# The order of the calls in a software-pipelined two-layer transformer kernel: three engine queues rearranged

## The chip, the cores and the metric

The kernel runs on one core of a Trainium2 chip. A core has a matrix engine (TensorE, PE in the rows; its weight loads are PEld), VectorE (DVE), ScalarE (ACT), GpSimd (POOL) and SyncE (SP), which here issues all data transfers. Each engine works through its own list of instructions in order, and engines meet only at semaphores. The metric is the device time of one execution in microseconds (us), as the median of some runs.

## The reference

For 32 sequences of 256 tokens with 128 features, four blocks follow one another, each on a normalised input and with a residual sum:

```
x = x + attn0(layernorm(x))   # 16 heads of 8, causal softmax, biases
x = x + moe(layernorm(x))     # 8 experts of 128, silu(gate) * up, weighed by a routing rule
x = x + attn1(layernorm(x))   # scores with a slope per head; p = ((s/(|s|+1) + 1)/2)**power, normalised by its sum
x = x + ffn(layernorm(x))     # 352 hidden; inputs, weights and the hidden layer rounded to 4-bit floats in blocks of 16
```

The routing rule takes weights exp(-dist/0.1) for experts inside a zone, and the two nearest experts where none is inside.

## The kernel before, in words

The sequences are software-pipelined. Every engine runs the same function `body(i, par)` for i from -3 to 35; an unrolled start and end stand around a loop of two bodies. One body holds, at the same time, stages of seven sequences: `nn` = i+2 (queries and keys of attention 0 are made), `nx` = i+1 (its row maxima), `a0` = i (attention 0), `f0` = i-1 (the experts), `a1` = i-2 (attention 1), `t1` = i-3 (the end of attention 1, then the gate of the last block), `f1` = i-4 (the rest of the last block). A call for a sequence outside 0..31 is skipped.

Nothing plans the order: it is the order in which each engine's `body` writes its calls. An engine that meets a wait holds back all that is written behind it. What bears on the change:

- `scores0` and `scores1` (L503, L506) write the scores of a pair of heads into one of two score banks, `sc0` and `sc1`. Attention 1 uses them in turn: `a1_abs`, then `a1_rcp` (a logarithm, L815, and an exponential, L817) on ACT, then `g_pair` on DVE (L1126), which sets the score bank free; `scores1` of pair p waits for `g_pair` of pair p-2 (pair 1 waits for `combine`). `square` (ACT, L822) and a mask (POOL, L1421) follow, and `values` (L543) multiplies by V; `g_pair` from pair 4 on needs a buffer that `values(a1, 0)` frees.
- The bank `mm_b` passes from call to call. `make_v("a0", nx)` (L457) writes it and waits, in its first line, for `x_ready[1]` of sequence a0, that is for DVE's `residual("a0", a0)` (L1153), which has read the output of `project` (L570) from it.
- `residual` is followed by `norm(1, a0)` on DVE (L1053 to L1057), `apply_norm` on POOL (L1400 to L1407), `turn_x(1)` and `route` on PE (L437, L576), and `route_exp` on ACT (L839). On POOL, the masks of pairs 1 and 2 stand behind that `apply_norm`.
- `max_pair` on PE (L473 to L479) and `read_max` on DVE (L1095) take turns on the bank `max_scores`; `turn_max` (L488) and `copy_max` (ACT, L797) end them, and `f1_gate` (L611) waits for the latter. `f1_turn` (L629) is copied by `f1_copy_hT` (ACT, L853 and L854), and its second half waits for the copy of the first.
- In body -1 alone, DVE rounds the weights of the last block (`quantise_weights`) and PE turns them (`turn_fp4_weights`); PE then waits until DVE has copied them (`setup_done`).
- `rest` and `split` on DVE (L1065 to L1080) cut queries and keys into parts, which SP sends to DRAM and back.

Of the kernel before, what the change touches and what calls it, by code (L numbers as in the profile page):

```python
# [70 lines left out]
def build(nc, B, x, wq0, wk0, wv0, bq0, bk0, bv0, wo0, bo0, wg, wu, wd, wr, temp,  # L71
          wq1, wk1, wv1, wo1, slopes, power, fg, fu, fd, out):
    ctx = ExitStack()
    with ctx:
# [135 lines left out]
        at = {}  # L210
# [189 lines left out]
        def _(pe):  # L400
# [239 lines left out]
            def body(i, par):  # L640
# [18 lines left out]
                if active(t1):  # L659
                    values("a1", t1, 3)  # L660
                if isinstance(i, int) and i == -1:
                    turn_fp4_weights()
                if active(a0):
                    scores0(a0, par, 1)
                if active(a1):
                    make_v("a1", a1, par)
                if active(f0):
                    ups(f0, 1)
                if active(t1):
                    turn_out("a1", t1)  # L670
                if active(a0):
                    scores0(a0, par, 2)
                if active(f0):
                    ups(f0, 2)
# [6 lines left out]
                if active(f0):  # L681
                    ups(f0, 3)
                if active(a0):
# [6 lines left out]
                if active(f0):  # L690
                    downs(f0, 0)
                if active(a0):
# [3 lines left out]
                if active(nx):  # L696
                    max_pair(nx, odd, 0)
# [8 lines left out]
                if active(a0):  # L706
                    values("a0", a0, 2)
                    values("a0", a0, 3)
                if active(f0):
                    downs(f0, 3)  # L710
                if active(a1):
# [5 lines left out]
                if active(a0):  # L717
                    turn_normalised("a0", a0)
                    project("a0", a0)
                if active(nx):  # L720
                    max_pair(nx, odd, 2)
                if active(a1):
                    scores1(a1, par, 3)
                if active(nx):
                    make_v("a0", nx, odd)
                if active(a1):
                    scores1(a1, par, 4)
                if active(nx):
                    max_pair(nx, odd, 3)
# [6 lines left out]
                if active(a1):  # L736
                    scores1(a1, par, 5)
# [20 lines left out]
                if active(f1):  # L758
                    f1_turn(f1, 1)
# [779 lines left out]
```

## Time and profile before

| | us |
|---|---|
| median of 3 runs | 1988.17 (1987.51 to 1990.83) |
| the profiled execution | 1988.28 |
| its span, first to last instruction | 1986.5 |

| engine | PE | PE weight loads | DVE | ACT | POOL |
|---|---|---|---|---|---|
| busy us | 1625.8 | 978.1 | 1438.9 | 1385.1 | 762.5 |
| share | 82% | 49% | 72% | 70% | 38% |

The mean granted TensorE clock is 0.816 of full speed. A bracket at the end of a row of the timeline tells how long the engine sat idle before it and what it waited for. A busy share is an average over stages with different limits. The body that starts at 1017.06 us stands for the others in most of the rows below.

### The profile page before, as it was taken

The page shows a single profiled execution, that of the slowest core. Times are in us where ns is not written, and L with a number is a line of the kernel's source. Part 1 is how long each engine was busy: PE and PEld are TensorE (multiplying, and loading weights), DVE is VectorE, ACT ScalarE, POOL GpSimd, SP SyncE. Part 2 cuts the span into 40 slices and gives each one's busy share as a digit, 9 for nine tenths or more (in the row PEclk, how much of TensorE's full clock was granted, in tenths as well). Part 3 has the DMA queues.
Part 4 walks back from the last instruction along what each step waited for, and adds up shares of the span by engine and source line. Part 5 has one row for each costly group of instructions (what it writes and reads, how often), then busy time and mean ns, then how long its engine had stood idle before and what let it go on. Part 6 is the DMA issues. An engine that isn't in the chain of part 4 may idle for free. (4 is left out here: it accounts for less than half of the span.)

```text
span 1986.5 us, 40320 instructions
## 1 busy us (share of the span) xinstructions
PE 1625.8 (82%) x12813; PEld 978.1 (49%) x12813; DVE 1438.9 (72%) x3615; ACT 1385.1 (70%) x2059; POOL 762.5 (38%) x1008
## 2 busy tenths in 40 slices
PE   0267889898998889888998889889999889888644
PEld 0135455555555555555555555555555555555422
DVE  5545678778778877877778787877877877776644
ACT  1034777777777877777777877877777787777662
POOL 1013344444344344444344434444434443334311
PEclk9978777888878877888888877888888877788766
DMA  2112121222222211222212222122212222111100
GB/s 63 47 35 81 64 63 61 75 76 64 65 68 74 62 64 51 74 74 71 62 64 75 69 64 64 53 74 75 66 62 70 75 64 62 50 49 49 49 27 9
DMA packets 106087, 122.30 MB, mean 62 GB/s; under 512 B 19940, under 2 KB 89220, under 8 KB 101928
## 3 DMA queue, kind: packets, MB, share of 16 engines
q1 hardware_dynamic: 106024, 121.52, 19.6%
q8 instruction: 32, 0.52, 0.1%
q14 instruction: 31, 0.25, 0.0%
HBM read 90.79 MB, written 29.62 MB: 61 GB/s over the span
## 5 line engine op out<-in xcount | busy, mean ns | idle before, releaser
L802 ACT ACTIVATE work<-sc 128x768 f32<-128x768 f32 x256 | 207.5, 811 | 213.1 <-PE sc L506 211.7
L1095 DVE TENSOR_REDUCE mx<-max_scores 128x6 f32<-128x768 f32 x256 | 244.5, 955 | 135.5 <-PE max_scores L479 130.2
L1443 POOL TENSOR_TENSOR work<-work,wts_all 128x512 f32<-128x512 f32 x128 | 221.4, 1740 | 291.2 <-DVE work L1218 277.1
L1421 POOL TENSOR_SCALAR_AFFINE_SELECT work<-work 128x512 f32<-128x512 f32 x256 | 164.2, 647 | 349.8 <-ACT work L822 346.2
L809 ACT ACTIVATE work<-sc,mhalf 128x768 f32<-128x768 f32 x256 | 228.2, 891 | 94.8 <-PE sc L506 92.9
L1126 DVE SCALAR_TENSOR_TENSOR work<-sc,work 128x768 f32<-128x768 f32 x256 | 242.7, 952 | 63.3 <-ACT work L817 38.4
L543 PE MATMUL ot<-work,V_a 128*32 128x256 f32 (+1 forms) x4096 | 256.2, 382 | 0.8 <-POOL work L1421 0.8
L503 PE MATMUL sc<-QS_a,KS_a 64*128 64x256 bf16 x1024 | 160.7, 311 | 113.3 <-DVE work L1126 83.7
L817 ACT ACTIVATE work<-work 128x768 f32<-128x768 f32 x256 | 215.8, 843 | 8.1
L815 ACT ACTIVATE work<-work 128x768 f32<-128x768 f32 x256 | 215.9, 844 | 1.1
L822 ACT ACTIVATE work<-work 128x768 f32<-128x768 f32 x256 | 210.4, 834 | 0.3 <-DVE work L1126 0.2
L1400 POOL TENSOR_SCALAR veps<-mv 128x2 f32<-128x2 f32 x128 | 25.5, 199 | 479.9 <-DVE mv L1057 478.8
L543 PEld LDWEIGHTS ot<-work,V_a 128*32 128x32 f32 x4096 | 120.6, 122 | 115.9 <-issue 76.4
L473 PE MATMUL max_scores<-causal,identb 128*128 128x256 bf16 x512 | 132.5, 353 | 39.9 <-DVE mx L1095 37.0
L503 PEld LDWEIGHTS sc<-QS_a,KS_a 64*128 64x128 bf16 x1024 | 50.4, 95 | 226.8 <-DVE work L1126 124.7
L604 PE MATMUL sc<-Wd,work 128*128 128x128 f32 x1024 | 148.4, 288 | 0.4 <-DVE work L1218 0.4
L594 PE MATMUL sc<-xT,Wu 128*128 128x256 f32 x512 | 141.6, 399 | 1.3 <-ACT work L848 1.0
L604 PEld LDWEIGHTS sc<-Wd,work 128*128 128x128 f32 x1024 | 124.3, 192 | 21.6 <-issue 20.9
L584 PE MATMUL sc<-xT,Wg 128*128 128x256 f32 x512 | 126.5, 392 | 2.1 <-DVE work L1126 2.1
L506 PE MATMUL sc<-QS_a,KS_a 64*128 64x128 bf16 x1024 | 126.0, 243 | 0.0
L1218 DVE TENSOR_TENSOR work<-sc,work 128x512 f32<-128x512 f32 x128 | 87.5, 685 | 47.5 <-PE sc L594 47.5
L1407 POOL TENSOR_SCALAR xh<-x_a,mv,rstd 128x128 f32<-128x128 f32 x128 | 107.1, 842 | 16.1 <-POOL rstd L1402 16.1
(184 smaller groups left out, 3301.8 us busy)
## 6 DMA issues: line engine op xcount, KB each, us to landing
wts_all<-wts_dram SPq DMA_DIRECT2D x32, 1024.0 KB, 4.9
parts_a<-qkp_a SPq DMA_DIRECT2D x128, 192.0 KB, 2.1
QS_a<-parts_a SPq DMA_DIRECT2D x128, 96.0 KB
KS_a<-parts_a SPq DMA_DIRECT2D x128, 96.0 KB
QS_a<-parts_a SPq DMA_DIRECT2D x128, 64.0 KB
KS_a<-parts_a SPq DMA_DIRECT2D x128, 64.0 KB
x_in<-in_x SPq DMA_DIRECT2D x32, 128.0 KB, 2.1
QS_a<-parts_a SPq DMA_DIRECT2D x128, 32.0 KB
```

What stands on the lines that cost most here:

```text
L503: mm(o[:, j, 0:T], k[j][:, 0:P], q[j][:], start=not masked, stop=not masked, skip_group_check=True, tile_position=(HALF * j, 0))
L543: last = mm(o[:, 0:cols], V[a][:, t, h, :], src, start=g % 2 == 0 and t == 0, stop=g % 2 == 1 and t == 1, tile_position=(0, c), skip_group ...
L604: last = mm(SC[0][:, t, 0:D], hg[:, e, t * P:(t + 1) * P], Wd[:, e, :], start=e == 0, stop=e == E - 1)
L802: A(PT["a0"][p % RING0][:], SC[1][:, :, 0:BLK], ACT.Exp, scale=DH ** -0.5).then_inc(at["a0", "p_exp"], 1)
L809: A(r, SC[(p + 1) % 2][:, :, 0:BLK], ACT.Abs, bias=mhalf[:, 0:1]).then_inc(s_abs, 1)
L815: A(r, r, ACT.Ln, bias=1.0).then_inc(s_log, 1)
L817: A(r, r, ACT.Exp, scale=-1.0).then_inc(s_rcp, 1)
L822: A(z, z, ACT.Square).then_inc(s_gg, 1)
L1095: V_.tensor_reduce(mx3[:, 2 * p:2 * p + 2, :], MX[:, :, 0:BLK].rearrange("p j (b k) -> p j b k", k=P), AX.X, ALU.max).then_inc(s_max_read, 1)
L1126: V_.scalar_tensor_tensor(PT["a1"][p % RING1][:], SC[(p + 1) % 2][:, :, 0:BLK], 0.5, rcp[p % RRING][:], ALU.max, ALU.mult).then_inc(s_g, 1)
L1421: return G.affine_select(out=z, in_=z, compare_op=ALU.is_ge, fill=fill, base=0, pattern=[[0, 2], [0, 2], [1, P]], channel_multiplier=-1)
L1443: G.tensor_tensor(z, z, wts_all[:, :, 2 * u:2 * u + 2].rearrange("p t e -> p e t"), ALU.mult).then_inc(s_weighed, 1)
```

## The change

The calls of `body` are written in another order on PE, ACT and DVE. SP issues the same transfers in the same order, and POOL runs the same instructions in the same order: its part gains a function `split` that nothing calls. No operation, buffer or wait is added or taken away. A cut diff (`act`, `dve`, `pe` mark the engine in the first line of a piece; the `if active(...)` lines around calls are left in):

```diff
@@ pe body
+                if isinstance(i, int) and i == -1:
+                    turn_fp4_weights()
                 if active(a1):
                     make_qk("a1", a1, par)
...
                     ups(f0, 0)
+                if active(t1):
+                    values("a1", t1, 3)
+                if active(f0):
+                    ups(f0, 1)
+                if active(a1):
+                    make_v("a1", a1, par)
                 if active(nn):
                     make_qk("a0", nn, par)
...
                 if active(a0):
                     values("a0", a0, 2)
+                if active(f0):
+                    downs(f0, 3)
+                if active(a0):
                     values("a0", a0, 3)
-                if active(f0):
-                    downs(f0, 3)
+                if active(nx):
+                    max_pair(nx, odd, 2)
...
                     turn_normalised("a0", a0)
+                if active(a1):
+                    scores1(a1, par, 3)
+                if active(a0):
                     project("a0", a0)
...
+                if active(a1):
+                    scores1(a1, par, 5)
                 if active(a0):
                     turn_x(1, a0, MB)
...
+                if active(a0):
+                    route(a0)
                 if active(nx):
                     max_pair(nx, odd, 7)
-                if active(a0):
-                    route(a0)
+                if active(f1):
+                    f1_turn(f1, 0)
                 if active(a1):
                     scores1(a1, par, 7)
                 if active(f1):
-                    f1_turn(f1, 0)
+                    f1_turn(f1, 1)
                 if active(nx):
                     turn_max(nx)
                 if active(a1):
                     values("a1", a1, 1)
-                if active(f1):
-                    f1_turn(f1, 1)
@@ act body
                     square(a1, 0)
+                    a1_rcp(a1, 1)
                     a1_abs(a1, 2)
                 if active(a0):
                     copy_onT("a0", a0)
                 if active(a1):
-                    a1_rcp(a1, 1)
                     a1_rcp(a1, 2)
...
                     a1_abs(a1, 5)
+                    square(a1, 3)
                 if active(a0):
                     copy_xT(1, a0, MB)
                 if active(a1):
                     a1_rcp(a1, 5)
+                if active(a0):
+                    route_exp(a0)
+                if active(a1):
+                    square(a1, 4)
                     a1_abs(a1, 6)
-                    square(a1, 3)
-                if active(a0):
-                    route_exp(a0)
-                if active(a1):
                     a1_abs(a1, 7)
-                    square(a1, 4)
@@ dve body
+                if active(nn):
+                    split("a0", nn, 1)
                 if active(f1):
                     f1_quant_h(f1, 9)
...
                     read_max(nx, 0)
                 if active(nn):
-                    split("a0", nn, 1)
+                    split("a0", nn, 2)
...
                     f1_quant_x(t1, 8)
+                if active(a1):
+                    g_pair(a1, 1)
+                if active(nx):
+                    read_max(nx, 2)
+                if active(a1):
+                    g_pair(a1, 2)
                 if active(a0):
                     residual("a0", a0, par)
```

DVE in the loop, first body, before. `L973` is a step of a rounding, `L1153` the residual sum of attention 0, `L1126` is `g_pair` (of pair 1 on `sc0`, of pair 2 on `sc1`), `L1095` is `read_max`, `L1053` starts `norm(1)`:

```order
L973 TENSOR_TENSOR qv<-qv,qm 128x256
L1153 TENSOR_TENSOR x_a0<-mm_b,xb_0 128x256
L1124 REGISTER_ALU
L1126 SCALAR_TENSOR_TENSOR work<-sc0,work 128x768
L1092 REGISTER_ALU
L1095 TENSOR_REDUCE mx3<-max_scores 128x6
L1124 REGISTER_ALU
L1126 SCALAR_TENSOR_TENSOR work<-sc1,work 128x768
```

The same place of DVE in the changed kernel:

```order
L973 TENSOR_TENSOR qv<-qv,qm 128x256
L1124 REGISTER_ALU
L1126 SCALAR_TENSOR_TENSOR work<-sc0,work 128x768
L1092 REGISTER_ALU
L1095 TENSOR_REDUCE mx3<-max_scores 128x6
L1124 REGISTER_ALU
L1126 SCALAR_TENSOR_TENSOR work<-sc1,work 128x768
L1153 TENSOR_TENSOR x_a0<-mm_b,xb_0 128x256
```

The residual sum moved from ahead of both `g_pair` calls and the `read_max` between them to behind them.

PE at the same stage, before. `L564` and `L570` are `turn_normalised` and `project` of attention 0, `L473` to `L479` a `max_pair`, `L503` and `L506` a `scores1`, `L457` is `make_v`:

```order
L564 MATMUL mm_b<-ident,on_a0 128x128 x2
L570 MATMUL mm_b<-wo0_sb,onT_a0 128x128 x2
L467 REGISTER_ALU
L473 MATMUL max_scores<-causal,identb 128x2x128 x2
L476 MATMUL max_scores<-KS_a0_1,QS_a0_1 128x128 x2
L479 MATMUL max_scores<-KS_a0_1,QS_a0_1 128x256 x2
L527 REGISTER_ALU
L503 MATMUL sc0<-QS_a1_0,KS_a1_0 128x256 x2
L506 MATMUL sc0<-QS_a1_0,KS_a1_0 128x128 x2
L457 MATMUL mm_b<-wv0_sb,x0T_1 128x128 x2
```

The same place of PE in the changed kernel:

```order
L564 MATMUL mm_b<-ident,on_a0 128x128 x2
L527 REGISTER_ALU
L503 MATMUL sc0<-QS_a1_0,KS_a1_0 128x256 x2
L506 MATMUL sc0<-QS_a1_0,KS_a1_0 128x128 x2
L570 MATMUL mm_b<-wo0_sb,onT_a0 128x128 x2
L457 MATMUL mm_b<-wv0_sb,x0T_1 128x128 x2
L467 REGISTER_ALU
L473 MATMUL max_scores<-causal,identb 128x2x128 x2
L476 MATMUL max_scores<-KS_a0_1,QS_a0_1 128x128 x2
L479 MATMUL max_scores<-KS_a0_1,QS_a0_1 128x256 x2
```

`scores1` of pair 3 now stands ahead of `project`, and `make_v` right behind it, with a `max_pair` behind that; `max_pair` 2 has gone further up.

PE in body -1, before. `L437` turns the normalised input of sequence 1, `L445` to `L447` make its queries and keys, `L413` and `L416` turn the rounded weights:

```order
L437 MATMUL max_scores<-ident,xh0 128x128 x2
L445 MATMUL max_scores<-x0T_1,wq0_sb 128x128
L446 MATMUL max_scores<-x0T_1,wq0_sb 128x128
L447 MATMUL max_scores<-x0T_1,wk0_sb 128x256
L413 MATMUL sc0<-ident,fgu 128x88 x4
L413 MATMUL sc1<-ident,fgu 128x88 x4
L416 MATMUL ot<-ident,fdn 128x128 x2
L416 MATMUL ot<-ident,fdn 96x128
```

PE in body -1 of the changed kernel:

```order
L413 MATMUL sc0<-ident,fgu 128x88 x4
L413 MATMUL sc1<-ident,fgu 128x88 x4
L416 MATMUL ot<-ident,fdn 128x128 x2
L416 MATMUL ot<-ident,fdn 96x128
L437 MATMUL max_scores<-ident,xh0 128x128 x2
L445 MATMUL max_scores<-x0T_1,wq0_sb 128x128
L446 MATMUL max_scores<-x0T_1,wq0_sb 128x128
L447 MATMUL max_scores<-x0T_1,wk0_sb 128x256
```

The weights now go first, and sequence 1 after them.

## Rows read from the trace of the kernel before

**Rows 1.** The page, section 1: busy us (share) xinstructions, all engines.
```profile
PE 1625.8 (82%) x12813; PEld 978.1 (49%) x12813; DVE 1438.9 (72%) x3615; ACT 1385.1 (70%) x2059; POOL 762.5 (38%) x1008
```

**Rows 2.** Windows of two bodies: us, busy of PE, PEld, DVE, ACT, POOL, PEclk, DMA.
```profile
1017.06:1072.14 55.08, 48.84 (x402) 29.80 (x401) 43.79 (x110) 42.78 (x64) 23.62 (x31) 0.85 0.20 65
...
1182.40:1238.93 56.53, 51.58 (x402) 30.95 (x402) 43.69 (x110) 42.78 (x64) 23.73 (x31) 0.79 0.23 68
```

**Rows 3.** Windows, PE alone: us, busy (x), granted clock, DMA share, GB/s.
```profile
1012.40:1046.30 33.90, 31.23 (x288) 1.00 0.24 78
1046.50:1056.60 10.10, 8.76 (x56) 0.50 0.29 94
1056.80:1060.00 3.20, 2.22 (x24) 1.00 0.00 0
1060.30:1066.80 6.50, 5.46 (x29) 0.50 0.01 4
```

**Rows 4.** Timeline of PE, 1047 to 1070 us: start, duration, instruction, [idle before].
```profile
1047.17 0.40 PE L503 MATMUL sc<-QS_a,KS_a 64*128 64x256 bf16 x2 [1.60 <-DVE work L1126]
...
1047.60 1.22 PE L457 MATMUL mm_b<-wv_sb,x0T 128*128 128x128 f32 x4
...
1051.43 0.61 PE L473 MATMUL max_scores<-causal,identb 128*128 128x256 bf16 x2 [0.34 <-DVE mx L1095]
...
1052.70 0.69 PE L437 MATMUL mm_b<-ident,xh 128*128 128x128 f32 x2 [0.22 <-POOL xh L1407]
...
1054.72 1.51 PE L543 MATMUL ot<-work,V_a 128*32 128x256 f32 x16
...
1061.85 1.51 PE L543 MATMUL ot<-work,V_a 128*32 128x256 f32 x16
...
1063.99 2.56 PE L611 MATMUL max_scores<-WguT,xT 128*128 128x352 f32 x4
...
1069.77 0.86 PE L543 MATMUL ot<-work,V_a 128*32 128x256 f32 x16
```

**Rows 5.** Timeline of DVE, 1045 to 1057 us.
```profile
1045.83 0.42 DVE L1153 TENSOR_TENSOR x_a<-mm_b,xb 128x256 f32<-128x256 f32 x1
1046.17 0.95 DVE L1126 SCALAR_TENSOR_TENSOR work<-sc,work 128x768 f32<-128x768 f32 x1
...
1047.89 0.95 DVE L1126 SCALAR_TENSOR_TENSOR work<-sc,work 128x768 f32<-128x768 f32 x1
1048.76 0.48 DVE L1053 BATCH_NORM_STATS2 stats<-x_a 128x6 f32<-128x128 f32 x2
...
1056.30 0.96 DVE L1126 SCALAR_TENSOR_TENSOR work<-sc,work 128x768 f32<-128x768 f32 x1 [0.51 <-PE ot L543]
```

**Rows 6.** Timeline of ACT, 1046 to 1064 us.
```profile
1046.70 0.84 ACT L817 ACTIVATE work<-work 128x768 f32<-128x768 f32 x1
...
1055.90 0.84 ACT L817 ACTIVATE work<-work 128x768 f32<-128x768 f32 x1
1057.69 0.90 ACT L809 ACTIVATE work<-sc,mhalf 128x768 f32<-128x768 f32 x1 [0.95 <-PE sc L506]
1058.49 0.83 ACT L822 ACTIVATE work<-work 128x768 f32<-128x768 f32 x1
...
1061.23 0.36 ACT L853 COPY hqT<-mm_b 128x256 f32<-128x256 f32 x1
...
1063.27 0.35 ACT L797 COPY mT<-max_scores 48x256 bf16<-48x256 bf16 x1
```

**Rows 7.** Timeline of POOL, the masks of pairs 1 and 2.
```profile
1053.29 1.24 POOL L1421 TENSOR_SCALAR_AFFINE_SELECT work<-work 128x512 f32<-128x512 f32 x2
```

**Rows 8.** Timeline of PE in the start, body -1.
```profile
68.27 0.69 PE L437 MATMUL max_scores<-ident,xh 128*128 128x128 f32 x2 [31.03 <-POOL xh L1407]
...
84.82 0.59 PE L473 MATMUL max_scores<-causal,identb 128*128 128x256 bf16 x2 [2.67 <-DVE y L1043]
```

**Rows 9.** Timeline of ACT in the start, body -1.
```profile
71.91 0.47 ACT L791 ACTIVATE qkp_a<-max_scores,bk 128x256 bf16<-128x256 f32 x1
```

More of the change, by code:

```diff
@@ L656, in body @@
                     ups(f0, 0)
+                if active(t1):
[4 more added lines that the diff above has]
+                    make_v("a1", a1, par)
                 if active(nn):
                     make_qk("a0", nn, par)
[L659 to L662, printed above, removed]
                 if active(a0):
                     scores0(a0, par, 1)
-                if active(a1):
-                    make_v("a1", a1, par)
-                if active(f0):
-                    ups(f0, 1)
                 if active(t1):
                     turn_out("a1", t1)
+                if active(f0):
+                    ups(f0, 2)
                 if active(a0):
@@ L673, in body @@
                 if active(f0):
-                    ups(f0, 2)
+                    ups(f0, 3)
                 if active(a0):
@@ L691, in body @@
                     downs(f0, 0)
+                if active(nx):
+                    max_pair(nx, odd, 0)
                 if active(a0):
@@ L707, in body @@
                     values("a0", a0, 2)
-                    values("a0", a0, 3)
                 if active(f0):
                     downs(f0, 3)
+                if active(a0):
+                    values("a0", a0, 3)
+                if active(nx):
+                    max_pair(nx, odd, 2)
                 if active(a1):
@@ L718, in body @@
                     turn_normalised("a0", a0)
+                if active(a1):
+                    scores1(a1, par, 3)
+                if active(a0):
                     project("a0", a0)
                 if active(nx):
[L721 to L724, printed above, removed]
                     make_v("a0", nx, odd)
+                    max_pair(nx, odd, 3)
                 if active(a1):
                     scores1(a1, par, 4)
-                if active(nx):
-                    max_pair(nx, odd, 3)
                 if active(t1):
@@ L875, in body @@
                 if active(a0):
+                    exp_pair(a0, 2)
                     exp_pair(a0, 3)
@@ L1257, in body @@
                 odd = 1 - par
+                if isinstance(i, int) and i == -1:
+                    quantise_weights()
                 if active(f1):
@@ L1268, in body @@
                     split("a1", a1, 1)
+                if active(f1):
+                    f1_quant_h(f1, 5)
+                if active(a1):
                     split("a1", a1, 2)
@@ L1275, in body @@
                     f1_quant_h(f1, 7)
+                if active(f0):
+                    hidden(f0, 1)
                 if active(a1):
                     copy_v("a1", a1)
-                if isinstance(i, int) and i == -1:
-                    quantise_weights()
                 if active(t1):
@@ L1282, in body @@
                 if active(f0):
-                    hidden(f0, 1)
+                    hidden(f0, 2)
                 if active(f1):
@@ L1286, in body @@
                 if active(f0):
-                    hidden(f0, 2)
                     hidden(f0, 3)
@@ L1292, in body @@
                     rest("a0", nn)
+                if active(t1):
+                    norm(3, t1)
+                if active(nn):
+                    split("a0", nn, 1)
                 if active(f1):
                     f1_quant_h(f1, 9)
-                if active(t1):
-                    norm(3, t1)
                 if active(nx):
@@ L1310, in body @@
                 if active(t1):
-                    f1_quant_x(t1, 4)
+                    f1_quant_x(t1, 2)
+                    f1_quant_x(t1, 3)
                 if active(a1):
                     g_pair(a1, 0)
+                if active(t1):
+                    f1_quant_x(t1, 4)
+                    f1_quant_x(t1, 5)
+                    f1_quant_x(t1, 6)
                 if active(a0):
@@ L1316, in body @@
                 if active(t1):
-                    f1_quant_x(t1, 5)
-                if active(nn):
-                    split("a0", nn, 2)
-                if active(t1):
-                    f1_quant_x(t1, 6)
                     f1_quant_x(t1, 7)
@@ L1326, in body @@
                     f1_quant_x(t1, 8)
-                if active(a0):
-                    residual("a0", a0, par)
                 if active(a1):
@@ L1335, in body @@
                 if active(a0):
+                    residual("a0", a0, par)
                     norm(1, a0)
@@ L1415, in add_bias, with split @@
                 G.tensor_tensor(xb[par][:], X[0][:], bo[:, None, :].to_broadcast([P, TT, D]), ALU.add).then_inc(xb_ready, 1)
+            def split(a, n):
+                pool.wait_ge(at[a, "rest_ready"], count(n))
+                pool.wait_ge(at[a, "parts_kept"], 16 * count(n - 1, 2))
+                settle(pool)
+                G.tensor_copy(qkp[a][:, 1], qkr[a][:]).then_inc(at[a, "split_step"], 1)
+                pool.wait_ge(at[a, "split_step"], count(n))
+                G.tensor_tensor(qkp[a][:, 2], qkr[a][:], qkp[a][:, 1], ALU.subtract).then_inc(at[a, "parts_ready"], 1)
             def mask(z, fill):
```

18 lines of the change are left out of this document (3 added, 15 removed).

## The prediction, made before the changed kernel ran

> **What bounds the kernel now.** I read the busy shares first. PE has 82%, DVE 72%, ACT 70% [rows 1], so no engine is full and the average decides nothing. Windows of one body each come next: the bodies shown take 55.08 to 56.53 us, four in a row take 221.9 us in all (1017.06 to 1238.93), 55.5 us each, and PE's busy time in one grows as its granted clock sinks from 0.85 to 0.79, while DVE and ACT work the same 43.7 and 42.8 us [rows 2]. So each body has a stretch that PE's speed sets. The third view is PE's windows by clock: about 34 us at full clock (2.4 GHz), then half clock (1.2 GHz) from 1046.5 to 1066.8 but for 3.2 us in the middle [rows 3]. Last, the timelines of the engines side by side.
>
> They show two stages. From `f1_gate` (1063.99 in this body) to the first `scores1`, 29 us on, PE runs almost without a gap. Then comes the stage in which ACT turns attention 1's scores into probabilities and PE, DVE and ACT wait for each other: PE waits 1.60 us for `g_pair` 1 at 1047.17 [rows 4], and ACT, which from 1041.6 to 1056.7 hardly pauses, 0.95 us for scores at 1057.69 [rows 6]. That wait has this chain: POOL's normalised input, `turn_x(1)` at 1052.70, a `scores1`, a `max_pair`, `values(a1, 0)` at 1054.72, which takes 1.44 us at half clock (the next start is 1056.16), `g_pair` 4 at 1056.30 [rows 4, 5]. The stage ends in the copy of the maxima at 1063.27 [rows 6], for which `f1_gate` waits.
>
> **What the change moves.** The work is the same, instruction by instruction; POOL and SP keep their order. So each term is a shift of a chain.
>
> PE-bound stage: the same calls lie between `f1_gate` and the first `scores1`, and I find no call whose input comes later than PE reaches it. The nearest is the exponential of pair 2, which now stands behind the copy of the queries and keys; by the durations it is done about 0.1 us before PE asks. Cost 0, or a few tenths if that margin is gone. Swapping `downs` 3 ahead of `values` 3 removes a short wait and `max_pair` 2 fills its place: 0.
>
> `g_pair` 1: ACT's reciprocal of pair 1 loses one absolute value and one copy ahead of it (0.79 + 0.25 us between starts), and DVE loses a split (0.60) and the residual (0.34), so `g_pair` 1 comes at about 1045.2 instead of 1046.17 [rows 5]. But `g_pair` 2 waits for the reciprocal of pair 2, which ends at 1047.54 (1046.70 + 0.84) [rows 6] and keeps its place; it goes from 1047.89 to about 1047.5. The residual stands behind it, so 0.35 won is 0.34 spent: `norm(1)` stays at 1048.7 (1048.76 before) [rows 5]. Result 0.
>
> The residual itself moves from 1045.83 to about 1048.35, ends at 1048.7, and `make_v` on PE waits for it. Before, `make_v` started at 1047.60 [rows 4]; now 1048.8, with a `max_pair`, `scores1` 4, `turn_x(3)` and the rest queued behind it. From `make_v` to `values(a1, 0)` there are 7.12 us (1047.60 to 1054.72), 0.34 and 0.22 of them the printed waits [rows 4] and about 0.15 a wait for `g_pair` 2. That leaves 6.4 us of solid half-clock work: `values` at 1055.2, `g_pair` 4 at 1056.75. That is 0.45 us later than before. This is the cost.
>
> What pays is the clock. Before, it was at half speed from 1046.5 and came back at about 1056.7, after PE had run without a gap from 1052.70 [rows 3, 4]; the run that began at 1047.60 was broken by the waits of 0.34 and 0.22 and brought nothing back. In the changed order the calls behind `make_v` are all ready when PE reaches them (the maxima and `g_pair` 3 by 0.1 to 0.2 us), so the run from 1048.8 has no gap, and I expect full clock near 1053.5, about as far into this run as the rise at 1056.7 was into the one from 1052.70. A `max_pair` and `values` then run at full clock: `values` takes 0.79 us instead of 1.44 (1069.77 to 1070.56 against 1061.85 to 1063.29) and the `max_pair` 0.60 instead of 0.97. The masks set a floor: they end at 1054.53 (1053.29 + 1.24) [rows 7], so `values` ends at 1055.3 at the earliest. I take `g_pair` 4 at 1055.6: 0.7 us earlier, bounds 0.9 earlier and 0.45 later.
>
> ACT then does `square` 3 (0.75 us between starts) ahead of the place where it waited 0.95 [rows 6]. Its reciprocal 5 ends at 1057.5 instead of 1056.74, and with the scores of pair 6 and the routing there by then, it runs through to the copies of the turned hidden layer: these start at about 1060.2 instead of 1061.23. `f1_turn` 1 now waits for them and stands ahead of `turn_max` and `values(a1, 1)`; before, only `f1_turn` 1 did, behind the two. From the end of the copies (1060.7) the three take 0.3 + 2.14 us at half clock (1063.99 less 1061.85 [rows 4]) plus a handover: `f1_gate` at 1063.3, 0.7 us early. In bodies like 1182 to 1239, where the clock is at half for the whole stage, the same working gives about 0.5. I take 0.6.
>
> **The rule against it.** PE's idle time ahead of `make_v` gathers into two longer waits (before `scores1` 3 and before `make_v`), and full clock on the far side rests on an unbroken run. The Trainium skill, "TensorE: Matmul & The Clock Gate", section "A second HAM failure mode: psum-queue depth-cycling", says that an engine that pauses briefly between groups of matmuls swings between its two clocks and pays at each swing. The trace agrees: such a swing stands in the middle of the stage [rows 3]. By that rule any wait left in the new run keeps the low clock, and the time is the first rival's below.
>
> **The start.** In body -1, PE made sequence 1's queries and keys beside DVE's rounding: from 68.27 to 72.38 (71.91 + 0.47) [rows 8, 9], 4.1 us that cost nothing. Now PE first turns the weights and waits for `setup_done`; `rest` on DVE and with it the first `max_pair`, at 84.82 before [rows 8], come 4.1 to 4.3 us later, and all bodies behind them. The cover is gone, so this is paid once: +4 us. The table load of ACT, now ahead of the copy, wins nothing there. The drain of the pipeline I leave at 0 (bounds -3 to +3).
>
> **The sum.** Of the gaps between the 32 sequences about 29 carry all stages: 29 x -0.6 = -17, +4, together -13 us against the profiled execution's 1988.28 (span 1986.5 and 1.8 around it), which is the median (1988.17) within 0.1: 1975. A rounding towards the unmoved case, since three margins above are near 0.1 us, gives 1976.
>
> **Rivals.**
> 1. The clock does not come back early. For it: it needs a run without a gap, and margins of 0.1 to 0.2 us guard that; PE idles 1 us more ahead of `make_v`. Against: the run is 6.4 us of work with no late input by the durations. Then the residual's new place decides: `g_pair` 4 is 0.45 late, ACT's filled wait gives little back, `turn_max` and `values` at half clock stand behind the copies, and `f1_gate` comes 0.4 late (0.3 to 0.5): 29 x 0.4 + 4 = +16: 2004. It is slower from the point where the residual ends later than about 1048, if the clock is unmoved.
> 2. The gains and the loss cancel in the body (the clock comes back in two bodies of four, or `f1_turn` 1 ahead of `turn_max` eats the gain): 0 to -0.15 a body and +4: 1984 to 1992, 1988.
> 3. The gain in the clock carries over: full clock also at `turn_max`, `values` and `f1_gate`. The first two then give 0.65 and more, `f1_gate` up to 1.2: about -1.0 a body, -29 + 4 = -25: 1963.
> 4. The change does not do what its words say: it names five queues and moves three. That costs and gives nothing.
>
> **How the numbers follow.** Forecast (1967 to 1984) 0.44; rival 1 0.34; rival 2 0.14; rival 3 0.08. The range takes the forecast and rival 3 whole enough on one side and rival 1 up to its middle on the other: 1957 to 2006. A measurement of this kernel can tell about 0.2%, 4 us, from no change: faster 0.52, same 0.14, slower 0.34. The forecast's own range is 1967 to 1984.
>
> **What would show it.** Right: in windows at the same place of a body, PE at full clock some 3 us earlier than 1056.7 in this one; ACT's wait ahead of the score of pair 6 gone or turned into one ahead of `route_exp` under 0.7 us; a PE wait ahead of L457 released by DVE's residual, of about 1 us; the first `max_pair` at 89; bodies of 54.9 us on the mean. Wrong: the clock unmoved and bodies of 55.8 us (rival 1); a wait of PE in front of a `scores0`, which would break the first step; a first `max_pair` at 85.

## The result: 1972.5 us, 0.9% faster

The changed kernel takes 1972.47 us (median of 4 runs, 1971.62 to 1973.33) against 1987.84 us before (4 runs beside it, 1987.24 to 1990.83). The ratio is 0.9913, 95% interval 0.9900 to 0.9927. The profiled execution took 1972.64 us, its span is 1970.9.

The page of the changed kernel, the line of busy times, as in [rows 1]:

```profile
PE 1566.4 (79%) x12813; PEld 974.9 (49%) x12813; DVE 1408.8 (71%) x3615; ACT 1378.9 (70%) x2058; POOL 786.6 (40%) x1008
```

The same number of matmuls keeps PE busy 59 us less than before, and the mean granted clock is 0.850 instead of 0.816. Less busy time alone would not show the clock: DVE too has the same 3615 instructions and is busy 30 us less, 28 of them in one product (L974, `hq`: 1863 ns each before, 985 now; why is not shown). That product lies between the first `hq` product and ACT's first absolute value, and this stretch keeps its length (20.68 and 20.70 us, below). Windows of two bodies of the changed kernel, PE alone (us, busy and count, granted clock, DMA share, GB/s), each from one first absolute value of attention 1 (ACT, L809) to the next:

```profile
977.43:1032.05 54.62, 47.53 (x402) 0.88 0.22 68
1032.05:1086.66 54.61, 47.58 (x402) 0.87 0.22 68
```

Four bodies in a row of the kernel before, cut at the same instruction:

```profile
704.03:759.38 55.35, 50.01 (x402) 0.81 0.21 67
759.38:815.87 56.49, 51.55 (x402) 0.79 0.21 66
815.87:870.97 55.10, 48.87 (x402) 0.85 0.22 67
870.97:925.88 54.91, 48.59 (x402) 0.84 0.21 67
```

Before, these four lengths repeat in that order, 55.46 us on the mean. Now every steady body takes 54.60 to 54.62 us. The reader should note which bodies became shorter: the one of 56.49 us by 1.9, the others by 0.7, 0.5 and 0.3.

The stage by PE's clock, in the body that lies 5.68 us earlier than that of [rows 3]:

```profile
1006.00:1039.50 33.50, 31.26 (x289) 1.00 0.32 97
1039.60:1046.30 6.70, 4.68 (x24) 0.55 0.14 43
1046.50:1053.10 6.60, 5.72 (x61) 0.95 0.07 20
1053.30:1060.00 6.70, 5.04 (x25) 0.55 0.01 4
```

Where the clock rises, in short windows of PE alone:

```profile
1046.80:1047.00 0.20, 0.20 (x4) 0.50 0.00 0
1047.20:1047.40 0.20, 0.20 (x6) 1.00 0.00 0
```

The full clock in the middle of the stage begins some 4 us earlier than in [rows 3] (about 1047.1, which is 1052.8 in the time of before, against 1056.7) and lasts about 7 us instead of 3.

The timelines of PE, DVE and ACT there (start, duration, instruction, idle time before and its releaser), to be set beside [rows 4 to 6] with 5.68 us added:

```profile
1043.28 1.22 PE L457 MATMUL mm_b<-wv_sb,x0T 128*128 128x128 f32 x4 [1.09 <-DVE x_a L1153]
...
1049.00 0.86 PE L543 MATMUL ot<-work,V_a 128*32 128x256 f32 x16
...
1054.96 0.90 PE L629 MATMUL mm_b<-ident,hq 128*128 128x128 f32 x3 [1.67 <-ACT hqT L854]
...
1056.14 1.51 PE L543 MATMUL ot<-work,V_a 128*32 128x256 f32 x16
1057.58 2.71 PE L611 MATMUL max_scores<-WguT,xT 128*128 128x352 f32 x4
```

```profile
1039.53 0.95 DVE L1126 SCALAR_TENSOR_TENSOR work<-sc,work 128x768 f32<-128x768 f32 x1
...
1042.81 0.41 DVE L1153 TENSOR_TENSOR x_a<-mm_b,xb 128x256 f32<-128x256 f32 x1
1043.26 0.49 DVE L1053 BATCH_NORM_STATS2 stats<-x_a 128x6 f32<-128x128 f32 x2
...
1049.99 0.95 DVE L1126 SCALAR_TENSOR_TENSOR work<-sc,work 128x768 f32<-128x768 f32 x1
```

```profile
1051.91 0.27 ACT L839 ACTIVATE eneg<-mm_b,ntinv 128x16 f32<-128x16 f32 x1
1052.08 0.83 ACT L822 ACTIVATE work<-work 128x768 f32<-128x768 f32 x1
1052.82 1.68 ACT L809 ACTIVATE work<-sc,mhalf 128x768 f32<-128x768 f32 x2
1054.38 0.38 ACT L853 COPY hqT<-mm_b 128x256 f32<-128x256 f32 x1
...
1056.44 0.35 ACT L797 COPY mT<-max_scores 48x256 bf16<-48x256 bf16 x1
```

`values(a1, 0)` (L543, 1049.00) now takes 0.86 us and not 1.51, ACT runs through to the copy of the hidden layer, and PE waits there for ACT (1.67 us) where ACT had waited for PE. Over the whole run, ACT's idle time ahead of its absolute values, before and then in the changed kernel (from the pages: busy, mean ns, idle, releaser):

```profile
L809 ACT ACTIVATE work<-sc,mhalf 128x768 f32<-128x768 f32 x256 | 228.2, 891 | 94.8 <-PE sc L506 92.9
```

```profile
L809 ACT ACTIVATE work<-sc,mhalf 128x768 f32<-128x768 f32 x256 | 225.4, 892 | 41.5 <-PE sc L506 41.4
```

**Where the 15.6 us of span come from.** From the start to the first product of `hq` on DVE: 295.7 us before, 300.3 now (+4.6). From the first to the 26th of them: 1386.9 and 1366.3 (-20.6, 0.82 a body). From there to the last: 287.3 and 287.6 (+0.3).

Twenty steady bodies of each kernel, cut at four events and averaged (worked out from the timelines). The stages are: `hq` product to ACT's first absolute value; from there to the copy of the maxima `mT` (ACT's stage, with ACT's idle time in it in brackets); to `f1_gate`; to the next `hq` product.

| kernel | body | hq to abs | abs to mT (ACT idle) | mT to gate | gate to hq |
|---|---|---|---|---|---|
| before | 55.46 | 20.68 | 26.08 (2.64) | 0.60 | 8.10 |
| changed | 54.61 | 20.70 | 24.39 (1.00) | 1.14 | 8.38 |

ACT's stage gives 1.69 us, of which 1.64 was idle time of ACT. `f1_gate` gives 0.54 back, since `values(a1, 1)` now stands between the copies and it, and 0.28 more is lost behind, where PE leaves the low clock later.

### The profile page after: what moved, and what is told of

Same layout as the page of the kernel before. It is cut to its first block and busy times, and to the rows that moved or that the text cites. A ratio compares the mean times of both kernels' runs of the same rounds, so it can differ in the third digit from the quotient of the medians.

```text
span 1970.9 us, 40319 instructions
## 1 busy us (share of the span) xinstructions
PE 1566.4 (79%) x12813; PEld 974.9 (49%) x12813; DVE 1408.8 (71%) x3615; ACT 1378.9 (70%) x2058; POOL 786.6 (40%) x1008
## 5 line engine op out<-in xcount | busy, mean ns | idle before, releaser
L1095 DVE TENSOR_REDUCE mx<-max_scores 128x6 f32<-128x768 f32 x256 | 243.9, 953 | 137.2 <-PE max_scores L479 137.1
L1126 DVE SCALAR_TENSOR_TENSOR work<-sc,work 128x768 f32<-128x768 f32 x256 | 241.2, 953 | 64.6 <-ACT work L817 39.1
L809 ACT ACTIVATE work<-sc,mhalf 128x768 f32<-128x768 f32 x256 | 225.4, 892 | 41.5 <-PE sc L506 41.4
L543 PE MATMUL ot<-work,V_a 128*32 128x256 f32 (+1 forms) x4096 | 246.6, 364 | 0.2 <-POOL work L1431 0.2
L503 PE MATMUL sc<-QS_a,KS_a 64*128 64x256 bf16 x1024 | 155.2, 300 | 102.8 <-DVE work L1126 91.4
L543 PEld LDWEIGHTS ot<-work,V_a 128*32 128x32 f32 x4096 | 114.8, 117 | 108.4 <-issue 54.9
L503 PEld LDWEIGHTS sc<-QS_a,KS_a 64*128 64x128 bf16 x1024 | 51.3, 97 | 198.7 <-DVE work L1126 121.7
L473 PE MATMUL max_scores<-causal,identb 128*128 128x256 bf16 x512 | 119.9, 323 | 35.8 <-DVE mx L1095 28.7
L1409 POOL TENSOR_SCALAR xh<-x_a,mv,rstd 128x128 f32<-128x128 f32 x128 | 114.7, 901 | 16.1 <-POOL rstd L1404 16.1
L506 PE MATMUL sc<-QS_a,KS_a 64*128 64x128 bf16 x1024 | 120.7, 232 | 0.0
L784 ACT COPY xT<-mm_b 128x256 f32<-128x256 f32 x96 | 35.1, 365 | 108.9 <-PE mm_b L437 108.9
```

The source lines that it names most:

```text
L503: mm(o[:, j, 0:T], k[j][:, 0:P], q[j][:], start=not masked, stop=not masked, skip_group_check=True, tile_position=(HALF * j, 0))
L543: last = mm(o[:, 0:cols], V[a][:, t, h, :], src, start=g % 2 == 0 and t == 0, stop=g % 2 == 1 and t == 1, tile_position=(0, c), skip_group ...
L809: A(r, SC[(p + 1) % 2][:, :, 0:BLK], ACT.Abs, bias=mhalf[:, 0:1]).then_inc(s_abs, 1)
L1095: V_.tensor_reduce(mx3[:, 2 * p:2 * p + 2, :], MX[:, :, 0:BLK].rearrange("p j (b k) -> p j b k", k=P), AX.X, ALU.max).then_inc(s_max_read, 1)
L1126: V_.scalar_tensor_tensor(PT["a1"][p % RING1][:], SC[(p + 1) % 2][:, :, 0:BLK], 0.5, rcp[p % RRING][:], ALU.max, ALU.mult).then_inc(s_g, 1)
```

## The experiments

All have the operations of the changed kernel except where an edit says otherwise. "Body" is the mean of twenty steady ones, as in the table. A ratio is to the kernel before, measured again beside each group of experiments (medians of 1989.16 to 1992.21 us), so times of different groups compare only to within a few us; bodies compare better.

**1. The start put back.** `turn_fp4_weights` goes behind `make_qk` of sequence 1 again:

```diff
@@ pe body
-                if isinstance(i, int) and i == -1:
-                    turn_fp4_weights()
...
                     make_qk("a0", nn, par)
+                if isinstance(i, int) and i == -1:
+                    turn_fp4_weights()
```

> Theory (the start is paid once): turn_fp4_weights back behind make_qk of sequence 1 takes 4.2 to 4.6 us off the changed kernel (1972.5): 1968. The first max_pair at 85 instead of 89.3. Rival (the shift is absorbed by later waits): 1972, no change.

Measured 1968.61 us (1967.69 to 1974.18), ratio 0.9895 [0.9873, 0.9917]; span 1967.5, 3.4 less than the changed kernel. The first `hq` product came at 296.8 instead of 300.3 and the bodies stayed at 54.61. So the start costs 3.5 us, and only once. The first `max_pair` of each, of the changed kernel and then of this one:

```profile
89.31 0.61 PE L473 MATMUL max_scores<-causal,identb 128*128 128x256 bf16 x2 [1.84 <-DVE qkr_a L1066]
```

```profile
84.85 0.59 PE L473 MATMUL max_scores<-causal,identb 128*128 128x256 bf16 x2 [2.67 <-DVE y L1043]
```

**2. `scores1` 5 behind `turn_x(1)` again.**

> turn_x(1) stands ahead of scores1 5 again. Theory A (the clock comes back because PE's run behind make_v has no gap): turn_x(1) would be reached at about 1047.3 in the body at 1011, its input is ready at 1047.2, so there is hardly a gap; the clock still comes back and the time stays within 4 us of 1972.5, or, where the gap opens, the clock comes back a step later and bodies go to 55.2 us: 1985 to 1990. Theory B (the order of the two calls alone gives the gain by taking scores1 5 out of the chain to g_pair 4): each body 0.2 us longer whatever the clock does, 1978.

Measured 1975.08 us (1973.18 to 1977.94), 0.9925 [0.9907, 0.9943]; bodies of 54.61. This edit of the change is worth nothing in the body.

**3. The tail of PE's stage as before**: `max_pair` 7, `route`, `scores1` 7, `f1_turn` 0, `turn_max`, `values(a1, 1)`, `f1_turn` 1, with ACT and DVE in the new order.

> The tail of PE's stage as before: route behind max_pair 7, f1_turn behind scores1 7 and behind values(a1, 1). Theory A (the gain is the early clock, not the tail): the copies of the hidden layer come no earlier, route_exp is 0.6 us later on ACT, and f1_gate moves by -0.3 to +0.5 us a body: 1963 to 1985. Theory B (the tail's order carries the gain): back to 1988.

Measured 2009.25 us (2004.95 to 2014.41), 1.0101 [1.0081, 1.0122]. Neither theory had this: the tail's old order does not give back the gain, it costs 37 us. Bodies of 56.11 us on the mean, but of very different lengths. Two that follow each other:

```profile
993.96:1048.70 54.74, 47.16 (x402) 0.88 0.22 68
1048.70:1106.06 57.36, 51.11 (x402) 0.79 0.21 65
```

**4. PE's waits filled in the first half of the stage.** 16 matmuls a body of a constant by the identity go into PSUM that is free then; nothing reads them.

```diff
+            def fill(bank, n):
+                for _ in range(n):
+                    mm(bank.rearrange("p (b k) -> p b k", k=P), identb[:], causal[:, None, :].to_broadcast([P, 4, P]),
+                       start=True, stop=True, skip_group_check=True)
...
+                    fill(MB[:], 5)
+                pe.wait_ge(at[a, "on_ready"], count(n))
...
                     turn_normalised("a0", a0)
+                    fill(OT[:], 7)
...
                     project("a0", a0)
+                    fill(OT[:], 4)
```

> Extra matmuls whose result nobody reads (16 of 128 x 512 in bf16 a body) fill PE's waits ahead of turn_normalised, scores1 3 and make_v of attention 0. Theory A (PE's clock in this stage sets the body's length): the clock does not fall at 1040 in the body at 1011, at least not before 1046; the calls from make_v on run at full clock, and with the stage after it: bodies 0.3 to 1.0 us shorter, 1945 to 1965. Theory B (waits for ACT set it, the clock follows): no change or slower by the added work, 1972 to 1980.

Measured 1977.80 us (1977.06 to 1980.24), 0.9939 [0.9922, 0.9955]. The clock in ACT's stage of one body, PE alone, first its first 14 us and then the next 6:

```profile
1032.97:1046.97 14.00, 11.84 (x108) 1.00 0.25 77
1046.97:1052.97 6.00, 5.30 (x48) 0.72 0.07 22
```

The fillers do hold the clock for 14 us in which the changed kernel has about 6 at half speed, and the body is 54.62 all the same. In that half ACT hardly waits for PE; a faster PE gives nothing there. (Of the 4.4 us more of span, 2.3 lie in the 25th body, 1.1 behind the 26th `hq` product and 0.9 ahead of the steady bodies.)

**5 and 6. Half of the change each.** 5 has ACT's new order in the kernel before; 6 has PE's and DVE's new orders with ACT's old one.

> ACT's new order alone in the kernel before. Theory A (a body is as long as ACT's waits between its first absolute value and the copy of the maxima make it: 2.64 us a body before, 1.00 after): with PE's old order route stands behind max_pair 7 and ACT's route_exp now ahead of the absolute values 6 and 7, so ACT waits some 3 us there; bodies 56.0 us, 2000 to 2010. Theory B (ACT's order is what helps, the others follow): 1975 to 1985.

> The new orders of PE and DVE with ACT's old order. Theory A: ACT still waits less than before, since the scores of pair 6 and the routing come earlier, but nothing fills the wait that is left: 1.3 to 2.0 us of waits a body, bodies 54.8 to 55.3 us, 1977 to 1990 with the start's 4.4 us. Theory B (ACT's order is what helps): 1988 to 1995.

Measured 2064.08 us, 1.0372 [1.0355, 1.0389], and 2065.03 us, 1.0374 [1.0357, 1.0392]. Bodies of 58.02 us in both, where all four expectations had 1975 to 2010 us. ACT idles 4.26 and 4.41 us a body in its stage, and from 16 to 20 us into that stage the clock is at half in each of 21 bodies, in both. In 5 a part of the loss has nothing to do with that: the stretch from `hq` to the first absolute value takes 21.63 us instead of 20.68, and PE now waits 0.70 us there for ACT's `copy_x0T`, which the new order of ACT has put behind `copy_qk`. In 6 it takes 20.70. The orders of PE and of ACT are one edit.

**7. `values(a1, 1)` ahead of `f1_turn` 1 and `turn_max`**, on top of 1.

> The changed kernel with the start mended (turn_fp4_weights behind make_qk of sequence 1) and values(a1, 1) moved ahead of f1_turn 1 and turn_max, into PE's wait of 1.67 us for the copies. Theory A (behind ACT's stage the way goes over f1_turn 1, turn_max, values at half clock, 1.14 us past the copy of the maxima): f1_gate comes 0.9 to 1.1 us earlier a body, unless the clock falls otherwise: 1968.6 - 25 = 1943. Rival (the body keeps to 54.6 us as in every kernel so far whose clock comes back in the stage): 1968.

Measured 1966.59 us (1963.96 to 1971.56), 0.9885 [0.9866, 0.9905]. From `mT` to the gate it is 0.49 us instead of 1.14, but ACT idles 1.79 instead of 1.00. The mean body stays at 54.61; single ones are of 54.0, 55.05 and 55.4 us. What this edit wins in one place (0.65, and 0.17 behind the gate) is lost in another (0.81 in ACT's stage).

**8. `route` behind `max_pair` 7 again**, nothing else.

```diff
-                if active(a0):
-                    route(a0)
                 if active(nx):
                     max_pair(nx, odd, 7)
+                if active(a0):
+                    route(a0)
```

> The changed kernel with only route put back behind max_pair 7 on PE. Theory A (in e3_tail ACT waited 3.16 us for route, and that made its bodies 1.5 us longer): most of the loss of e3_tail comes back by this one call, bodies 55.3 to 56.2 us, 1990 to 2010. Rival (the places of f1_turn did it): 1972 to 1976.

Measured 2017.67 us (2014.20 to 2019.60), 1.0137 [1.0120, 1.0154]. A swap of two neighbours costs 45 us, 1.7 us a body. A `max_pair` takes 0.6 to 0.97 us here, so the swap by itself cannot cost 1.7. The bodies show what does. They alternate without exception: 11 of 55.05 us and 10 of 57.58 to 57.60. Two that follow each other:

```profile
998.63:1053.69 55.06, 47.24 (x402) 29.50 (x400) 43.12 (x110) 42.60 (x65) 24.59 (x31) 0.88 0.22 67
1053.69:1111.28 57.59, 50.56 (x402) 30.73 (x400) 43.41 (x110) 42.68 (x65) 24.65 (x31) 0.79 0.21 64
```

And PE's clock in both, from 8 to 16 and from 16 to 20 us behind the start of ACT's stage:

```profile
1006.63:1014.63 8.00, 6.23 (x36) 0.58 0.09 29
1014.63:1018.63 4.00, 2.71 (x34) 1.00 0.11 33
1061.69:1069.69 8.00, 6.31 (x36) 0.50 0.09 28
1069.69:1073.69 4.00, 3.80 (x30) 0.50 0.11 33
```

Both start `make_v` at the same distance, 11.23 and 11.22 us in, and run from there without a printed idle time (gaps of about 0.1 us are left, as ahead of 1013.00 and of 1068.05). In the first body the clock rises between 3 and 4 us into this run; in the second it stays at half, although no idle time is printed in that run for 9.3 us (1064.91 to 1074.22). The run, in the one body and in the other:

```profile
1009.86 1.22 PE L457 MATMUL mm_b<-wv_sb,x0T 128*128 128x128 f32 x4 [1.10 <-DVE x_a L1153]
...
1013.00 0.58 PE L473 MATMUL max_scores<-causal,identb 128*128 128x256 bf16 x2
...
1015.50 0.86 PE L543 MATMUL ot<-work,V_a 128*32 128x256 f32 x16
```

```profile
1064.91 1.22 PE L457 MATMUL mm_b<-wv_sb,x0T 128*128 128x128 f32 x4 [1.09 <-DVE x_a L1153]
...
1068.05 0.61 PE L473 MATMUL max_scores<-causal,identb 128*128 128x256 bf16 x2
...
1071.13 1.51 PE L543 MATMUL ot<-work,V_a 128*32 128x256 f32 x16
```

ACT then waits for the routing, in the same two bodies:

```profile
1019.62 0.27 ACT L839 ACTIVATE eneg<-mm_b,ntinv 128x16 f32<-128x16 f32 x1 [1.13 <-PE mm_b L576]
```

```profile
1076.70 0.27 ACT L839 ACTIVATE eneg<-mm_b,ntinv 128x16 f32<-128x16 f32 x1 [3.16 <-PE mm_b L576]
```

What differs ahead of the run is the fall of the clock, half a microsecond earlier in the second body. PE alone, from 7 to 8 us in:

```profile
1005.63:1006.63 1.00, 0.00 (x0) 0.98 0.43 123
1060.69:1061.69 1.00, 0.00 (x0) 0.76 0.46 156
```

This is the cleanest experiment of the study, and not one that I had planned: the same instructions, at the same distances for 14 us, with and without the clock, and the body is 2.5 us shorter with it. As far as these bodies tell, it also gives the price of the swap apart from the clock: those with the clock take 55.05, 0.44 more than the bodies of the changed kernel.

So I sorted the bodies of every run by PE's granted clock between 16 and 20 us behind the first absolute value (21 bodies each, their number and mean length):

| kernel | at full clock | in part | at half |
|---|---|---|---|
| before | none | 11: 54.98 | 10: 55.92 |
| changed, and 1 and 2 | all: 54.61 | none | none |
| 3, tail | 6: 54.86 | 6: 55.53 | 9: 57.25 |
| 4, fillers early | 14: 54.51 | 7: 54.84 | none |
| 5, ACT alone; 6, PE and DVE alone | none | none | all: 58.02 |
| 7, `values` early | 10: 54.01 | 5: 55.05 | 6: 55.37 |
| 8, `route` | 11: 55.05 | none | 10: 57.59 |

In every kernel that has bodies of the last column beside others, the former are longer on the mean than those with the most clock, by 0.9 to 2.5 us. In 4, where none is at half, full against part is worth 0.3. A column does not fix the length (before, 55.35 and 56.49 both stand in the last), and this table sorts, it does not set the clock; 9 and 12 do that. What the change does is to have all of its steady bodies in the first column.

**9. PE's clock held through the whole stage.** 7 with 34 fillers a body, in every wait of the stage (18 at the places of 4, one ahead of `max_pair` 4 and one ahead of `scores1` 5, and 14 of half the width, into the half of a bank that is free, around `f1_turn` 1 and ahead of `f1_gate`):

```diff
                 if active(a1):
                     values("a1", a1, 1)
+                if active(a1):
+                    fill_half(6)
                 if active(f1):
                     f1_turn(f1, 1)
                 if active(nx):
                     turn_max(nx)
+                if active(a1):
+                    fill_half(8)
                 if active(t1):
                     f1_gate(t1)
```

> e7_v1 with extra matmuls that nobody reads in every wait of PE's stage, the two behind scores1 7 included. Theory A (what kept the bodies of e4_fill and e7_v1 at 54.6 us was that each lacked the other: with PE at full clock f1_gate alone takes 1.3 us instead of 2.5, and with values moved nothing stands between the copy of the maxima and it): PE at full clock for nearly the whole body, 0.6 us between the copy and f1_gate and 7.0 from f1_gate to the product on DVE instead of 8.4: bodies 52.5 to 53.5 us, 1910 to 1940. Rival (the added work takes back what the clock gives, or the clock falls all the same): 54.6 us, 1965 to 1975.

Measured 1922.26 us (1920.98 to 1924.70), ratio 0.9658 [0.9641, 0.9675]. This is the fastest kernel of the study, by 2.5% against the changed one. The page's line of granted clock in 40 slices, of the changed kernel and of this one:

```profile
PEclk9987778889888888988988888888898888778766
```

```profile
PEclk9998999999999999999999999999999999998766
```

The mean body is 53.02 us. Against the changed kernel ACT's stage gives 0.17, `mT` to gate 0.63, gate to `hq` 0.80. So once the middle is in order, it is the tail of the stage and the first calls behind `f1_gate` that pay for the clock.

**10. The same idea in the old order**, 14 fillers in the first half of the stage.

> The kernel before, its order unchanged, with 14 extra matmuls of 128 x 512 in bf16 a body in PE's waits ahead of turn_normalised, project and scores1 3 of this stage. Theory A (ACT's 2.64 us of waits come from max_pair and values(a1, 0) at half clock): at full clock there, ACT waits 1.2 to 1.8 us a body and bodies are 54.5 to 55.0 us: 1955 to 1972. Theory C (the order decides, not the clock): 1985 to 1995, with PE's clock higher.

Measured 1984.30 us (1980.75 to 1986.19), 0.9973 [0.9959, 0.9986], bodies of 55.30. The clock stands at full for the first 14 us and then falls:

```profile
1036.78:1050.78 14.00, 11.49 (x110) 1.00 0.18 54
1050.78:1062.78 12.00, 10.34 (x78) 0.53 0.15 47
```

The time lies between the two theories' ranges. As in 4, the clock in the first 14 us gives little. The bodies sort as those of before: 13 of 54.88 with part of the clock at 16 to 20 us, 8 of 55.92 without.

**11. 9 with `values(a1, 1)` back at its late place.** Here 6 half fillers come between `values` 0 and 1, which build one sum in the other half of the same bank. Other than the expectation has it, this kernel no longer computes what the reference does (its output is 0.12 away from it, relatively; that of 9 is not). That the fillers between the two disturb the sum is my reading and not shown. The number of instructions and their sizes are those of 9, so the time can be set beside it.

> The fastest kernel so far (1922.3 us: the changed order, turn_fp4_weights late, values(a1, 1) early, PE's waits filled with matmuls into unused PSUM), but with values(a1, 1) behind f1_turn 1 and turn_max again, as the change has it. The fillers compute nothing that is read. Theory 1, the place of values(a1, 1) costs only by its own duration between the copies and f1_gate: at full clock it takes 0.86 us against 0.35 us of ACT's copy of the maxima beside it, so 0.4 to 0.5 us a body more, bodies of 53.4 to 53.5 us and 1934 to 1938 us. Theory 2, the early place is what let the bodies fall below 54.6 us: bodies of 54.6 us again and 1966 to 1978 us. Theory 3, the clock alone did it: bodies of 53.0 us, 1920 to 1927 us.

Measured 1928.69 us (1927.76 to 1929.08), 0.9686 [0.9670, 0.9703]. 19 of 21 bodies take 53.00 to 53.01 us, two take 55.07 and 53.22. Between the theories of 0.45 us a body and of nothing, it is next to nothing in the steady body: `mT` to gate is 0.53 longer, gate to `hq` 0.41 shorter. The place of `values(a1, 1)` is not what brought 9 its gain.

**12. The old order with all waits filled.**

> The kernel before, in its own order, with all of PE's waits between turn_normalised and f1_gate filled with matmuls into unused PSUM, of which nothing is read: is the changed order worth anything once PE keeps its clock? Theory 1, the order is worth it: ACT's waits stay at 2 us or more a body and the bodies at 54.5 to 55.3 us, 1960 to 1985 us, so the order is worth 1.5 us a body or more at full clock too. Theory 2, the clock was all: bodies of 53.0 to 53.5 us, 1920 to 1940 us. Half-filled before, this order had bodies of 55.30 us and a clock of 0.875.

Measured 1968.02 us (1963.18 to 1969.66), 0.9879 [0.9859, 0.9899]; bodies of 54.64. Neither theory had this. With the clock ACT idles 1.03 us in its stage, not 2.64, and the stage takes 24.39: just what the changed order reaches with the clock at half for much of the stage. So the gain of the change in ACT's stage can be had without its order. The rest of the body does not tell what the old order is worth, as my fillers are on the path there, and the clock still falls at the end of the stage (at half from about 1050.8 to 1054.1 here):

```profile
1052.55 1.46 PE L565 MATMUL ot<-causal,identb 128*128 128x256 bf16 x6
1053.80 0.67 PE L644 MATMUL mm_b<-ident,hq 128*128 128x128 f32 x3
1054.31 1.04 PE L565 MATMUL ot<-causal,identb 128*128 128x256 bf16 x8
1055.18 1.35 PE L626 MATMUL max_scores<-WguT,xT 128*128 128x352 f32 x4
```

L565 are the fillers. By the starts, 1.25 and 0.87 us of them stand ahead of `f1_gate`, whose input, ACT's copy of the maxima, had started at 1052.35 and takes 0.35. From `mT` to gate this kernel has 2.84 us where 9 has 0.51. How much of the 1.6 us a body between 12 and 9 is the order, beyond the 0.17 of ACT's stage, stays open.

## Why the prediction came out as it did

1976 was forecast, 1957 to 2006 the range, and the time is 1972.5. By its steps:

**The PE-bound stage, 0.** It held: `hq` to the first absolute value is 20.68 and 20.70 us. No wait ahead of a `scores0` appeared.

**The places inside the stage.** With 5.68 added, `g_pair` 1 came at 1045.2 (forecast 1045.2), `g_pair` 2 at 1047.6 (1047.5), the residual at 1048.5 (1048.35), `norm(1)` at 1048.9 (1048.7), `make_v` at 1048.96 (1048.8) with a wait of 1.09 us for the residual (about 1 us forecast), `g_pair` 4 at 1055.67 (1055.6), the copies of the hidden layer at 1060.06 (1060.2), `f1_gate` at 1063.26 (1063.3). Durations and waits of the profile, moved with care, carry this far.

**The clock.** The forecast had it back near 1053.5, and it was back by about 1052.8, so the run of `values` and the `max_pair` behind it is at full clock, as written. That this is what pays is borne out by 8, where bodies with and without it differ by 2.5 us, and by 12, where fillers hold the clock in the old order and ACT's stage is as short as in the changed one. Rival 1, no early return, would have been right in every second body had `route` been left behind `max_pair` 7, and 8 came out slower than before, as that rival is. Its sum was 0.4 us a body to the worse; the half-clock bodies of 8 lose 2.1 against the mean before (57.59 less 55.46). It was the right rival, and as far as 8 tells, its price was sized far too low; the changed kernel itself never ran without the clock in a steady body, and 8 also carries the later place of `route`.

**The step that failed: what brings the clock back.** I wrote that an unbroken run from `make_v` brings it back. A run without a printed idle time is not enough: in 8 it did so in one body and not in the next, from the same distance. What differed was the fall, half a microsecond earlier in the one that stayed low. So where the rise comes depends on when in time a body begins, not on the instructions alone. The Trainium skill, "TensorE: Matmul & The Clock Gate", section "What's actually happening" in its Part 1, has it that the window in which activity is judged is free-running and is not reset when the kernel starts, so that the point of the rise depends on where in a window the work falls. The trace agrees: before, the four bodies that follow each other in turn have the same 402 instructions on PE and granted clocks of 0.81, 0.79, 0.85 and 0.84. The changed kernel gets the rise in each steady body. That this is because each takes as long as the last, and so meets the clock in the same place, fits the equal lengths but was not tested by itself. I did not foresee it; a forecast of "each body alike" or "every second one" could not be had from the order of the calls.

**The size, 0.6 a body.** It was 0.85 over the steady ones. The term that was mis-sized is that for bodies with half clock throughout, put at "about 0.5": those went from 55.35 and 56.49 to 54.61, by 0.7 and 1.9. For the bodies like that of [rows 3] I had 0.7, and they gave 0.5 (55.10 to 54.61); the fourth kind gave 0.3. I had worked a shift through one chain, when more than half of the gain is that the slowest kind of body no longer occurs.

**The tail.** `f1_turn` 1 ahead of `turn_max` and `values` was in the working, and it costs: 0.54 us from `mT` to the gate. The clock behind the gate, which I held to be unmoved, costs 0.28.

**The start, +4.** It is +4.6 to the first `hq` product, and 3.5 of it comes back with `turn_fp4_weights` alone (1). The first `max_pair` stands at 89.31; 89 was forecast.

**The drain, 0.** It is 0.3.

**The sum.** 29 bodies at -0.6 and +4 gave -13, and a rounding to 1976 was added. The run has 25 bodies at -0.82, a start of +4.6 and a drain of 0.3: -15.6 of span. The number of bodies was too high and the gain of one too low, and these two errors partly cancel: the closeness of the forecast owes something to that. Rival 3 (1963) supposed full clock at `turn_max`, `values` and `f1_gate` too; 9 shows that the clock there is worth far more than its 0.4 us a body over the forecast: 1.6 against 1 and 7.

**The rule weighed against it.** The Trainium skill, "TensorE: Matmul & The Clock Gate", section "A second HAM failure mode: psum-queue depth-cycling", has an engine with short pauses swing between its clocks. As the prediction applied that, a wait left in the run would keep it low. In the changed kernel the waits of 0.41 and 0.27 us came after the rise and did not undo it within the 7 us, and the rise failed in 8 in a run with none printed. So printed waits in the run did not decide the rise in 8, nor did short ones end it at once here; the long ones did go with the fall (at 1040.3, behind 1.39 us ahead of `turn_normalised` and in the 1.88 ahead of `scores1` 3).

## What to carry to other kernels

Sort the bodies of a loop by the granted clock in the stretch where engines hand work to each other before you average them: bodies of one kernel with the same instructions and another clock are a free experiment, and they priced it better than my chain did. A reordering that looks worth tenths of a microsecond can decide whether every body or every second one has the clock. Where TensorE has to wait, matmuls into unused PSUM paid here (34 a body; 44 us less in 9 than in 7), but they belong in front of waits that another engine sets, and only up to their length: in 12 they stood 2.1 us in the way.

## What the runs showed of the hardware

- The same run of matmuls, from the same distance into the body, rose to full clock between 3 and 4 us in one body and stayed at half for 9.3 us in the next (8).
- Bodies settle into patterns: one length (54.61 in the changed kernel, 1 and 2; 58.02 in 5 and 6, whose parts differ: 21.63 and 20.70 us up to the first absolute value, 27.72 and 28.09 in ACT's stage), two that alternate (55.05 and 57.59 in 8), or four (before). Small edits inside a body are absorbed: 2, 4 and 7 moved something by tenths of a microsecond and left the mean at 54.61 or 54.62, and the bodies of 12 come down to 54.61 and 54.62 as well. What picks these lengths stays open.
- Holding PE's clock for the first 14 us of the stage is worth nothing in the body (4), holding it for the rest as well 1.6 us (9 beside 7).
